# Dense graph layers on eight cores: one product of sums and one of values for both graphs of a group, loads of whole rows, a warm-up product held until the value weights land, and a new job order

## What was changed

`out` and `div` of layers 0 and 3 become four kinds. `sum` multiplies by `picks` for both graphs of the group in one product (256 columns wide where it was 128), `val` multiplies by the values of both graphs into a bank of its own, `inv` makes the factors from the sums on VectorE, and `div` multiplies. In layer 3 the last group keeps its two graphs apart. The buffers `turned`, `inverse`, `inverseT` and `outT` are twice as wide.

The weights of layer 0 come as three arrays and the features by group, so that each load reads one contiguous run for every partition; the order of the loads changes. The identity products at the start are 9 and not 12, and one more (`s_fill`) waits for the load of the value weights. The list of jobs is new throughout; only its two ends are shown.

```diff
-WARM_UP = 12
+WARM_UP = 9
+FILL = [1, 2, 2, 2]
...
-    p_scale.0.0 a_hi.0.0 a_hi.0.1 s_vec.0.1@1 a_lo.0.1 s_vecout.0.1 s_vec.0.3@1 w0_hi.0.0 w0_hi.0.1 s_vecout.0.3
-    w0_lo.0.0 w0_lo.0.1 a_lo.0.0 a_V.0.0@2 w0_hi.0.2 a_V.0.1@3 a_hi.1.1 w0_lo.0.2 a_Q.0.1@1 a_hi.1.0 a_vout.0.1
...
-    C_exp.3.3 C_exp.3.2 C_div.2.0 c_O.1.0@1 C_div.2.1 C_turn.3.0@0 c_V.3.0@2 C_turn.3.2@3 C_exp.3.1 c_ohi.2.1
-    c_vout.3.0 C_mul.3.0 c_stats.1.0 c_guess.1.0 c_ohi.2.0 C_turn.3.3@0 C_mul.3.2 c_olo.2.0 C_turn.3.1@2 C_mul.3.3
-    c_centre.1.0 C_mul.3.1 C_out.3.1@1 c_zn.1.0 c_olo.2.1 C_div.3.1 C_out.3.0@0 c_ohi.3.1 C_div.3.0 c_olo.3.1
-    c_ohi.3.0 c_O.2.0@3 c_olo.3.0 c_O.3.1@2 c_stats.2.0 c_guess.2.0 c_stats.3.1 c_guess.3.1 c_O.3.0@0 c_centre.2.0
-    c_stats.3.0 c_zn.2.0 c_centre.3.1 c_guess.3.0 c_centre.3.0 c_zn.3.1 c_zn.3.0""".split()
...
+    a_hi.0.0 a_hi.0.1 w0_hi.0.0 s_vec.0.1@1 w0_lo.0.0 s_vec.0.3@2 a_lo.0.0 a_lo.0.1 s_vecout.0.1 p_scale.0.0
+    s_fill.0.0@0 a_V.0.1@3 w0_hi.0.1 s_vecout.0.3 a_V.0.0@1 a_vout.0.1 w0_lo.0.1 a_Q.0.1@2 w0_hi.0.2 a_vout.0.0
+    a_split.0.0 a_Q.0.0@3 a_qout.0.1 a_hi.1.1 a_hi.1.0 a_lo.1.1 a_lo.1.0 a_qout.0.0 w0_lo.0.2 a_K.0.0@0 a_kout.0.0
...
+    C_max.3.2 c_ohi.1.0 C_turn.3.0@0 C_sum.2.0@3 C_max.3.3 c_olo.1.0 C_val.2.0@1 C_exp.3.2 c_olo.1.1 C_max.3.1
+    C_turn.3.2@2 C_exp.3.3 C_mul.3.0 C_inv.2.0 c_bias.3.0 C_mul.3.2 C_div.2.0 c_O.1.0@0 C_turn.3.3@3 c_stats.1.0
+    C_mul.3.3 C_exp.3.1 C_turn.3.1@2 C_mul.3.1 c_V.3.0@1 C_sum.3.1@3 c_centre.1.0 c_ohi.2.0 c_ohi.2.1 c_olo.2.0
+    C_sum.3.0@0 c_vout.3.0 c_olo.2.1 C_val.3.0@1 C_val.3.1@2 C_inv.3.1 c_guess.1.0 C_inv.3.0 C_div.3.1 C_div.3.0
+    c_O.2.0@3 c_zn.1.0 c_stats.2.0 c_ohi.3.1 c_ohi.3.0 c_olo.3.0 c_O.3.0@1 c_stats.3.0 c_olo.3.1 c_O.3.1@2 c_stats.3.1
+    c_centre.3.0 c_centre.3.1 c_guess.3.1 c_centre.2.0 c_guess.2.0 c_guess.3.0 c_zn.3.1 c_zn.2.0 c_zn.3.0""".split()
...
+         "C_turn": ["C_mul"], "A_sum": ["A_inv"], "A_val": ["A_div"], "C_sum": ["C_inv"], "C_val": ["C_div"],
...
+         "s_qk": ["s_qkout"], "s_vec": ["s_vecout"], "s_fill": []}
...
+        W0v, W0q, W0k = sb("w0v", [P, C, D + 2]), sb("w0q", [P, C, D]), sb("w0k", [P, C, D])
...
+        prob, probT = [room((W0q, W0k)[q // 2], q % 2) for q in range(GROUPS)], [room(w1, q) for q in range(GROUPS)]
...
+        turned, inverse, inverseT, outT = (sb(n, [P, 2, w]) for n, w in (("turned", G * P), ("inverse", G * C * R),
+                                                                        ("inverseT", G * C * P), ("outT", G * C * P)))
...
+        def products_of(st, q, n):
+
+            return graphs_of(q, n) if st == "C" else list(range(G))
+
+        def unit_of(st, q, g):
+
+            return g if st == "C" and q == LAST else 0
+
+        def out_of(st, q, g):
+
+            at = products_of(st, q, g).index(g)
+            return outT[:, out_turn(st, q, g), at * C * P:(at + 1) * C * P].rearrange("p (c i) -> p c i", c=C)
...
-            load(xT[0][:, :, :, :], xT_in[:, :, part(0), :], xT_loaded[0])
-            load(w0[:, :, 2 * D:3 * D + 2], w0_in[:, :, 2 * D:3 * D + 2], w0_loaded["V"])
-            load(w0[:, :, 0:2 * D], w0_in[:, :, 0:2 * D], w0_loaded["QK"])
-            load(xT[1][:, :, :, :], xT_in[:, :, part(1), :], xT_loaded[1])
+            load(xT[0][:, :, :, :], xT_in[0], xT_loaded[0])
+            load(W0v[:, :, :], w0v_in, w0_loaded["V"])
+            load(W0q[:, :, :], w0q_in, w0_loaded["Q"])
+            load(W0k[:, :, :], w0k_in, w0_loaded["K"])
+            load(xT[1][:, :, :, :], xT_in[1], xT_loaded[1])
             load(adjT[0][:, :, :], adjT_in[:, part(0), :], adjT_loaded[0])
+            load(xT[2][:, :, :, :], xT_in[2], xT_loaded[2])
             load(w1[:, :, :], w1_in, w1_loaded)
-            load(xT[2][:, :, :, :], xT_in[:, :, part(2), :], xT_loaded[2])
+            load(xT[3][:, :, :, :], xT_in[3], xT_loaded[3])
             load(adjT[1][:, :, :], adjT_in[:, part(1), :], adjT_loaded[1])
             load(adj[0][:, :, :], adj_in[:, part(0), :], adj_loaded[0])
-            load(xT[3][:, :, :, :], xT_in[:, :, part(3), :], xT_loaded[3])
             load(w2[:, :, :], w2_in, w2_loaded)
...
+                elif kind in ("A_inv", "C_inv"):
+                    st = kind[0]
+                    at = plan.turn("inv", st, q, n)
+                    turn, count = at % 2, len(products_of(st, q, n))
+                    if at >= 2:
+                        st_, q_, n_ = plan.rings["inv"][at - 2]
+                        for g in products_of(st_, q_, n_):
+                            gate.wait_ge(*end_of("A_res" if st_ == "A" else "c_olo", q_, g))
+                    gate.wait_ge(*end_of(f"{st}_sum", q, n))
+                    sums = turned[:, turn, 0:count * P]
+                    link(start(eng.transpose(sums, ps_of[f"{st}_sum", q, n][:, 0:count * P])))
+                    picked = sums.rearrange("p (g b a) -> p g b a", b=R, a=HD)[:, :, :, 0:C]
+                    ones_over = inverse[:, turn, 0:count * C * R]
+                    link(start(eng.reciprocal(ones_over.rearrange("p (g c b) -> p g b c", c=C, b=R), picked)))
+                    start(eng.transpose(inverseT[:, turn, 0:count * C * P].rearrange("p (b a) -> p b a", a=HD),
+                                        ones_over.unsqueeze(2).broadcast_to([P, count * C * R, HD])))\
+                        .then_inc(done[kind], 1)
                 elif kind in ("A_div", "C_div"):
                     st = kind[0]
-                    turn = out_turn(st, q, n)
-                    ps = ps_of[f"{st}_out", q, n]
-                    at = plan.turn("div", st, q, n)
-                    if at >= 2:
-                        st_, q_, n_ = plan.rings["div"][at - 2]
-                        gate.wait_ge(*end_of("A_res" if st_ == "A" else "c_olo", q_, n_))
-                    gate.wait_ge(*end_of(f"{st}_out", q, n))
-                    link(start(eng.transpose(turned[:, turn, :], ps[:, C * P:(C + 1) * P])))
-                    picked = turned[:, turn, :].rearrange("p (b a) -> p b a", a=32)[:, :, 0:C]
-                    link(start(eng.reciprocal(inverse[:, turn, :].rearrange("p (c b) -> p b c", c=C), picked)))
-                    link(start(eng.transpose(inverseT[:, turn, :].rearrange("p (b a) -> p b a", a=32),
-                                             inverse[:, turn, :].unsqueeze(2).broadcast_to([P, C * 4, 32]))))
-                    start(eng.tensor_tensor(outT[:, turn, :], ps[:, 0:C * P], inverseT[:, turn, :], ALU.mult))\
-                        .then_inc(done[kind], 1)
+                    turn, width = out_turn(st, q, n), len(products_of(st, q, n)) * C * P
+                    gate.wait_ge(*end_of(f"{st}_inv", q, n))
+                    gate.wait_ge(*end_of(f"{st}_val", q, n))
+                    start(eng.tensor_tensor(outT[:, turn, 0:width], ps_of[f"{st}_val", q, n][:, 0:width],
+                                            inverseT[:, turn, 0:width], ALU.mult)).then_inc(done[kind], 1)
...
-                elif kind in ("A_out", "C_out"):
-                    st = kind[0]
-                    gate.wait_ge(picks_made, 1)
-                    if st == "A":
-                        gate.wait_ge(*end_of("a_vout", q, n))
+                elif kind in ("A_sum", "C_sum", "A_val", "C_val"):
+                    st, graphs = kind[0], products_of(kind[0], q, n)
+                    if kind[2:] == "sum":
+                        gate.wait_ge(picks_made, 1)
+                    elif st == "A":
+                        for g in graphs:
+                            gate.wait_ge(*end_of("a_vout", q, g))
                     else:
                         gate.wait_ge(*end_of("c_vout", q, 0))
                     for r in range(R):
                         gate.wait_ge(*end_of(f"{st}_mul", q, r))
                     tile_of = [pT[:, plan.turn("mul", st, q, r) % OUTS] for r in range(R)]
-                    for c in range(C):
-                        for r in range(R):
-                            lanes = slice(HD * r, HD * (r + 1))
-                            mm(ps[lanes, c * P:(c + 1) * P], v[q][:, n, c * P + HD * r:c * P + HD * (r + 1)],
-                               tile_of[r][:, c, n, :],
-                               start=True, stop=True)
-                    for c in range(C):
-                        for r in range(R):
-                            lanes = slice(HD * r, HD * (r + 1))
-                            last = mm(ps[lanes, C * P:(C + 1) * P], picks[:, c, :], tile_of[r][:, c, n, :],
-                                      start=c == 0, stop=c == C - 1)
+                    if kind[2:] == "sum":
+                        for c in range(C):
+                            for r in range(R):
+                                last = mm(ps[HD * r:HD * (r + 1), 0:len(graphs) * P], picks[:, c, :],
+                                          flat(tile_of[r][:, c, graphs[0]:graphs[-1] + 1, :]),
+                                          start=c == 0, stop=c == C - 1)
+                    else:
```

(98 more changed lines are left out.)

43 lines of the change are left out of this document (5 added, 38 removed).

## The program it belongs to

```python
# layer 0: 8 heads of 32, the adjacency in the logits as a logarithm
q, k, v = (heads(x @ W + b) for W, b in ((W_q, b_q), (W_k, b_k), (W_v, b_v)))
s = einsum('bihd,bjhd->bhij', q, k) / sqrt(32) + (x @ w_g[:D])[:, i] + (x @ w_g[D:])[:, j] + b_g + log(adj + 1e-9)
x = einsum('bhij,bjhd->bihd', softmax(s), v) + x
# layer 1: one head, a mask, a layer norm
s = where(adj == 0, -1e18, (x @ Wq + bq) @ (x @ Wk + bk).T / sqrt(256))
x = layer_norm(x + where(adj == 0, 0, softmax(s)) @ x @ Wc) * gamma + beta
# layer 2: logits as a sum of a row and a column term
f = x @ fc_w.T + fc_b
s = leaky((f @ q_w + q_b) + (f @ k_w + k_b).T + (1 - adj) * -1e9)
x = softmax(s) @ f + x
# layer 3: 8 heads again, an output product, a layer norm
q, k, v = (heads(x @ W.T + b) for W, b in ((Wq, bq), (Wk, bk), (Wv, bv)))
a = softmax(q @ k.T / sqrt(32) + log(clip(adj, 1e-8)))
out = layer_norm(x + (a @ v) @ Wo.T + bo) * gamma + beta
```

## Where the time went without the edit

| | |
|---|---|
| median of 3 runs | 150.7 us (150.17 to 151.34) |
| profiled execution, its own time | 149.85 us |
| its span on the slowest core | 148.3 us (the other cores 144.8 to 148.2) |
| TensorE busy | 135.0 us, 91% of the span |
| VectorE busy | 110.1 us, 74% |
| ScalarE busy | 101.9 us, 69% |
| GpSimd busy | 60.3 us, 41% |

### Profiler output for the unedited kernel

The page is one execution under the profiler, slowest core; times in us unless marked ns, Lnnn a source line. Parts: engine busy times, 40 slices in busy tenths (PEclk is TensorE's granted clock), DMA queues, the critical chain, the costliest instruction groups (busy, mean ns, idle before and its releaser), DMA issues.

```text
span 148.2 us, 4235 instructions; the slowest of 8 cores (144.8 to 148.3 us)
## 1 busy us (share of the span) xinstructions
PE 135.0 (91%) x1632; PEld 126.4 (85%) x1632; DVE 110.1 (74%) x299; ACT 101.9 (69%) x340; POOL 60.3 (41%) x100
## 2 busy tenths in 40 slices
PE   5979999999999999999899999999999998949900
PEld 5969999899999999999899999999899997938800
DVE  4060054697679799998988779766889999997883
ACT  3337889979796497729696799987964973931310
POOL 1305139899980396517330806360029030030300
PEclk9986999999999999999999999999999999995985
DMA  2999983000000000000000000000000001002012
GB/s 70 192 287 301 322 249 76 4 2 7 0 4 0 4 0 0 2 4 0 4 0 0 2 4 0 0 0 4 4 0 2 4 0 75 0 0 73 4 57 85
DMA packets 4244, 6.84 MB, mean 46 GB/s; under 512 B 512, under 2 KB 3072, under 8 KB 4096
## 3 DMA queue, kind: packets, MB, share of 16 engines
q1 hardware_dynamic: 4080, 6.56, 15.3%
q10 hardware_dynamic: 144, 0.02, 0.1%
HBM read 5.52 MB, written 1.05 MB: 44 GB/s over the span
## 4 chain that ended last, share of the span: by engine, by line
PE 68%; DVE 25%; ACT 3%; issue 2%; POOL 0%; DVEq 0%; POOLq 0%
PE psum L702 56%; PE psum L705 12%; DVE pT L555 4%; DVE negmax L543 3%; DVE stats L605 2%; DVE row L638 2%; DVE row L630 2%; DVE row L626 1%; DVE inverseT L571 1%; DVE outT L573 1%; ACT w L473 1%; DVE rsquare L617 1%; DVE mv L608 1%; DVE rsquare L615 1%; DVE rstd L619 1%
## 5 line engine op out<-in xcount | busy, mean ns | idle before, releaser
L458 ACT ACTIVATE expS<-psum,negmax 128x128 f32<-128x128 f32 x128 | 36.1, 393 | 6.3 <-DVE negmax L543 6.3
L331 POOL TENSOR_TENSOR loT<-xT,hiT 128x256 fp32r<-128x256 f32 x24 | 17.7, 750 | 33.0 <-ACT hiT L410 32.8
L543 DVE TENSOR_REDUCE negmax<-psum 128x4 f32<-128x512 f32 x32 | 20.6, 683 | 9.9 <-PE psum L702 9.7
L555 DVE SCALAR_TENSOR_TENSOR pT<-adjT,psum 128x512 f32<-128x512 f32 x32 | 21.2, 682 | 5.7 <-PE psum L705 5.6
L705 PE MATMUL psum<-ident,expS 128*128 128x128 f32 x128 | 18.5, 277 | 0.0
L384 POOL TENSOR_TENSOR loT<-outT,hiT 128x256 fp32r<-128x256 f32 x8 | 5.8, 738 | 31.0 <-ACT hiT L499 31.0
L705 PEld LDWEIGHTS psum<-ident,expS 128*128 128x128 f32 x128 | 14.2, 140 | 1.3 <-issue 0.4
L702 PE MATMUL psum<-pT,v 128*32 128x128 f32 x256 | 11.0, 294 | 2.4 <-DVE pT L555 2.4
L410 ACT ACTIVATE hiT<-xT 128x256 fp32r<-128x256 f32 x24 | 9.6, 427 | 5.0 <-DMA xT<-xT_in 3.8
L702 PE MATMUL psum<-pT,picks 128*32 128x128 f32 x256 | 10.8, 291 | 0.0
L425 ACT ACTIVATE qT<-psum,columns 128x256 f32<-128x256 f32 x16 | 8.0, 499 | 3.9 <-PE psum L702 3.8
(11 more groups left out here) (176 smaller groups left out, 397.1 us busy)
## 6 DMA issues: line engine op xcount, KB each, us to landing
xT<-xT_in SPq DMA_DIRECT2D x4, 256.0 KB, 7.9
w<-w_in SPq DMA_DIRECT2D x2, 512.0 KB, 7.4
w<-w_in SPq DMA_DIRECT2D x1, 1024.0 KB, 10.7
w<-w_in SPq DMA_DIRECT2D x1, 769.0 KB, 9.3
out<-row SPq DMA_DIRECT2D x3, 256.0 KB, 2.5
adjT<-adjT_in SPq DMA_DIRECT2D x4, 128.0 KB, 7.8
adj<-adj_in SPq DMA_DIRECT2D x4, 128.0 KB, 7.7
w<-w_in SPq DMA_DIRECT2D x1, 258.0 KB, 5.1
```

Of the source, the lines that this page charges most:

```text
L331: start(eng.tensor_tensor(loT[q][:, n], xT[q][:, n], hiT[q][:, n].bitcast(fp32), ALU.subtract))\
L458: last = start(act(expS[:, t % EXPS, m, :], tiles[:, n, m // G, m % G, :], ACT.Exp, bias=negmax[:, n, m:m + 1]))
L543: start(eng.reduce_max(negmax[:, n, :], tiles[:, n].rearrange("p c g j -> p (c g) j"), axis=AX.X, negate=True)).then_inc(done[kind], 1)
L555: start(eng.scalar_tensor_tensor(out=pT[:, t % OUTS].rearrange("p c g i -> p c (g i)"), in0=merged(adjT[q][:, :, :]), scalar=least, in1=ps ...
```

## A guess before measuring

The prediction took TensorE to bound the kernel from about 10 to 119 us, with gains only at the two ends: 1.2 + 0.6 + 1.4 = 3.2 us off 150.7 us gives 147.5 us, range 144.3 to 150.6 us.

## Measured

The edit saved 3.3% of the run time.

The changed kernel takes 145.8 to 146.0 us where the kernel before took 150.2 to 151.3 us: a ratio of 0.9665 (95% interval 0.963 to 0.970), so 5.0 us less. In some executions one die of the chip ran slower as a whole (159 us in all), and such disturbed executions are left out of the times and ratios given here, of every kernel. The kernel before was run again beside the experiments and then had medians of 150.3 us and 150.2 us, half a microsecond less; differences of a few tenths from it are not to be read.

What follows compares the result with a forecast made beforehand.

Steps and rivals of the forecast that it cites:

- TensorE bounds the middle and has the same number of columns, so nothing comes of that stretch: About 10 to 119 us: products with `picks` become twice as wide and half as frequent, so nothing was counted.
- VectorE's saving there is off the path: In the stretch TensorE bounds, about 10 to 119 us, VectorE's saving from merging the sums was counted as nothing.
- The start, 1.2 us from the loads: Loads at the start: with whole rows the value weights should take 1.1 to 1.8 us, not 2.9; counted 1.2 us.
- The clock at the start, half of 1.2 us: Projections from 10.90 to about 13.4 us: the held product may keep the clock up; half of 1.2 us, 0.6 us.
- The end, 1.4 us: After 119 us: merged division, factors made earlier in the last group, perhaps a shorter 1.94 us wait; 1.4 us in all.
- The merged division, priced at 0.5 us: VectorE after 119 us: one merged division saves about 0.5 us against two, from steps of 683 and 424 ns.
- The sum: Whole kernel: 1.2 + 0.6 + 1.4 = 3.2 us off 150.7 us gives 147.5 us.
- The way to the other side, stalls because a merged job waits for both graphs: Middle: three more waits like that of 1.94 us and a falling clock, about 153.5 us; chance 0.11 of slower by over 1%.

## Looking back

### Why the forecast of 147.5 us was right in its direction and short by a third

**The measured outcome and its main cause.** The kernel fell from 150.8 us to 145.9 us. No one part does this. The main cause is the new list of jobs together with the two things it was fitted to, weights that land early and a division that is short: the list alone, with old loads and divisions graph by graph, took 151.1 us; the old list with both of them took 150.1 us; all three together take 145.9 us. Out of the finished kernel, the old list costs 4.2 us, the old loads 2.7 us and the divisions graph by graph 2.7 us. These add to 9.6 us, twice the gain, since the list needs both of the others and both need the list. The loads and the short division do not need each other: with one of them and the new list the kernel took 148.6 us, whichever it was.

On the slowest core TensorE's last product ended at 140.6 us before and at 135.5 us after, 5.1 us sooner. Two waits for pT that are gone make 2.4 us of this, and a fall of the clock behind the longer one that is gone too makes 1.7 us. The remaining 1.0 us is what the start and everything else brought. Behind the last product 1.1 us were lost again, so the span is 4.0 us shorter.

**TensorE bounds the middle and has the same number of columns, so nothing comes of that stretch.** This held. With 16 records 256 wide the sums took 0.88 us, with 32 records 128 wide 0.89 us. From 20 to 119 us TensorE stood idle for 0.6 us before and 0.3 us after.

**"VectorE's saving there is off the path."** This step was right for the old list and wrong for the new one. TensorE's records followed each other without gaps, but in the new list only because VectorE was just in time. With the divisions graph by graph VectorE was busy 3.8 us longer with their steps (21.1 us instead of 17.3 us) and the kernel took 2.7 us longer. On one core, followed job by job, 1.7 us of the delay arose in layer 0 between 15 and 63 us, in the stretch counted as nothing, and 0.9 us from layer 3 on. So the saving added nothing to the gain by itself; it kept the new list from losing in the middle what it gains at the end. In the old list it was worth nothing (150.1 us with merged divisions and new loads, 150.0 us with the new loads alone). Slack is a property of the list, and the list was changed too.

**The start, 1.2 us from the loads.** Right in its mechanism, and its size depended on the list. The value weights were taken up at 4.80 us instead of 7.32 us, 2.5 us sooner, where they were thought to land 1.1 to 1.8 us behind the features instead of 2.9 us. TensorE turned this into less, since it was still at its warm-up and at the products with columns: it began the first product with the value weights 0.5 us sooner and the first with their low part 1.1 us sooner. In the old list the loads brought 0.7 us by the ratio of the times, since the low part was made late and TensorE waited 0.7 us for it; in the new list, which splits the weights at once, putting the old loads back costs 2.7 us. The shorter warm-up, 9 products and not 12, may be a part of what the start brought; no run took it alone.

**The clock at the start, half of 1.2 us.** Not borne out on the core that sets the time. There the changed kernel ran its pairs at 0.63 us until 10.4 us, the length they have at 1.2 GHz, and at 0.40 us, as at 2.4 GHz, after that; the stretch only moved to the front. It did go from the others: before, seven of the eight cores had such a stretch, after, one. That the number differs between programs and executions is shown by the kernel with the divisions graph by graph, where five cores had it. Without the held product the kernel took 145.6 and 146.3 us, not clearly more.

**The end, 1.4 us.** Right in kind and too small: it was 3.0 us, the term that the forecast sized most wrongly. TensorE's waits of 1.94 and 0.44 us for pT are gone. The forecast missed what hung on the first: on the slowest core the clock had fallen to 1.2 GHz behind that wait (granted 0.52 from 133 to 136 us, 1.00 on six other cores). These are timeline lines of TensorE before, the first four of the slowest core and the last four of core 0:

```profile
133.05 1.05 PE L702 MATMUL psum<-pT,v 128*32 128x128 f32 x16 [1.94 <-DVE pT L555]
133.86 1.10 PE L702 MATMUL psum<-pT,picks 128*32 128x128 f32 x16
...
135.57 1.10 PE L702 MATMUL psum<-pT,picks 128*32 128x128 f32 x16
136.60 0.50 PE L702 MATMUL psum<-W3o_hi,hiT 128*128 128x256 f32 x2
```

```profile
132.48 0.64 PE L702 MATMUL psum<-pT,v 128*32 128x128 f32 x16 [1.93 <-DVE pT L555]
132.94 0.62 PE L702 MATMUL psum<-pT,picks 128*32 128x128 f32 x16
...
133.82 0.62 PE L702 MATMUL psum<-pT,picks 128*32 128x128 f32 x16
134.37 0.50 PE L702 MATMUL psum<-W3o_hi,hiT 128*128 128x256 f32 x2
```

The four sets of products took 3.5 us on the slowest core and 1.9 us on the other. All eight cores had the wait, two of them the fall of the clock, and these were the slowest, at 148.3 and 148.2 us; six without it were at 144.8 to 146.7 us. In one of the other executions of the kernel before no core was over 147.1 us, and it took 148.7 us. Since the time is that of the slowest core, the loss counted in full. Part of the gain went back behind the last product, where VectorE has the layer norms of two groups left: from the last product to the end of the span it was 7.7 us before and 8.8 us after. So the end brought 2.4 + 1.7 - 1.1 = 3.0 us. The merged division, priced at 0.5 us from two operations of different kinds, saved 0.68 us against two (2774 - 2099 ns).

**The sum.** Its terms were off in opposite directions, 3.0 us at the end for 1.4 us, and 1.0 us everywhere else for the 1.8 us counted at the start, so that 147.5 us came as near to 145.9 us as it did is partly luck.

**The way to the other side, stalls because a merged job waits for both graphs.** It did not happen in the new list, where the only wait of TensorE behind the warm-up that the view names is of 0.2 us. In the old list with merged jobs TensorE did wait, 2.9 us for pT where it had been 2.4 us, 0.7 us for exponentials and 0.5 us for the inverses.
